# Planned order of the adjacency contractions: each unit below the diagonal contracted as soon as it is turned, none kept back behind the degrees

**Profile.** One profiled execution on the slowest core, in us unless ns is written; L12 is line 12 of the kernel. 1 busy time (PEld: TensorE's weight loads), 2 busy tenths in 40 slices (PEclk: granted clock), 3 DMA queues, 4 the chain that ended last, 5 costly groups with the idle time before them and its releaser, 6 DMA issues. The chain is left out here.

```text
span 1650.7 us, 13568 instructions
## 1 busy us (share of the span) xinstructions
PE 1209.4 (73%) x3106; PEld 570.4 (35%) x3106; DVE 1128.7 (68%) x1364; ACT 701.1 (42%) x2961; POOL 916.6 (56%) x1210
## 2 busy tenths in 40 slices
PE   2115217256387397499499688999999999996698
PEld 1112113122143243244244334444444444442454
DVE  5453666667678778698669836887777677765644
ACT  3443444445455545545535501544444444435111
POOL 1021142424445556576558736899999999964002
PEclk9998658668789699699799898999999999997589
DMA  8996999989989989999869957898898988957555
GB/s 303 408 332 224 349 298 326 332 274 329 341 256 328 310 248 313 284 256 295 241 181 292 292 169 230 261 278 272 258 280 267 279 266 269 272 163 173 100 130 151
DMA packets 244016, 438.65 MB, mean 266 GB/s; under 512 B 88264, under 2 KB 138568, under 8 KB 243936
## 3 DMA queue, kind: packets, MB, share of 16 engines
q0 software_dynamic: 148992, 273.76, 57.0%
q1 hardware_dynamic: 94944, 164.03, 30.3%
HBM read 415.69 MB, written 20.97 MB: 265 GB/s over the span
## 5 line engine op out<-in xcount | busy, mean ns | idle before, releaser
L1479 POOL DMA_DIRECT2D raw<-in_adj x1024 | 729.1, 719 | 563.2 <-DVE part_n L1060 236.7
L678 PE MATMUL acc<-turned,store 128*128 128x512 f32 x2048 | 930.5, 611 | 64.0 <-DVE turned L1045 57.4
L1045 DVE STREAM_TRANSPOSE turned<-raw 128x2048 f32<-128x2048 f32 x256 | 585.4, 2295 | 196.3 <-PE acc L678 196.3
L678 PEld LDWEIGHTS acc<-turned,store 128*128 128x128 f32 x2048 | 400.0, 197 | 573.4 <-issue 535.0
L907 ACT ACTIVATE x_in<-raw 128x256 f32<-128x256 f32 x576 | 232.2, 404 | 350.2 <-DMA raw<-in_adj 262.1
L1064 DVE TENSOR_REDUCE part_c<-raw 128x3 f32<-128x768 f32 x144 | 135.6, 941 | 104.2 <-DMA raw<-in_adj 103.1
L973 ACT ACTIVATE turned<-turned,neg_mx 128x64 f32<-128x64 f32 x512 | 170.3, 338 | 19.6 <-POOL turned L1522 19.5
L1060 DVE TENSOR_REDUCE part_n<-raw 128x1 f32<-128x1024 f32 x112 | 132.2, 1205 | 57.5 <-DMA raw<-in_adj 57.5
L716 PE MATMUL bank_d<-mid,row_st 128*128 128x4 f32 x32 | 7.9, 352 | 222.1 <-DVE nat L1118 222.1
L903 ACT ACTIVATE x_in<-raw 128x1024 f32<-128x1024 f32 x112 | 118.3, 1056 | 89.9 <-DMA raw<-in_adj 85.5
L907 ACT ACTIVATION_READ_ACCUMULATOR x_in<-raw 128x1 f32 x576 | 107.4, 186 | 0.0
(11 more groups left out here) (212 smaller groups left out, 815.5 us busy)
## 6 DMA issues: line engine op xcount, KB each, us to landing
raw<-in_adj POOLq DMA_DIRECT2D x1024, 256.0 KB, 6.3
raw<-in_adj SPq DMA_DIRECT2D x112, 1024.0 KB, 10.0
sw_dram<-turned SPq DMA_DIRECT2D x64, 256.0 KB, 4.6
raw<-sw_dram SPq DMA_DIRECT2D x64, 256.0 KB, 7.1
store<-in_x SPq DMA_DIRECT2D x32, 128.0 KB, 11.3
x_in<-in_x SPq DMA_DIRECT2D x16, 256.0 KB, 5.3
out_x<-turned POOLq DMA_DIRECT2D x16, 256.0 KB, 5.0
store<-in_L_ffn_hy_in_w SPq DMA_DIRECT2D x9, 256.0 KB, 13.3
```

Of the source, the lines that this page charges most:

```text
L678: ins = pe.matmul(acc[b][:, :], support(u.J)[:, w, :], columns(u)[:, w, :], start=(u.first and w == 0), stop=(u.last and w == NW - 1), ski ...
L1045: dve.transpose(columns(u)[:, :, p.r * PR:(p.r + 1) * PR].rearrange("p w (u q) -> p u w q", q=Q), raw[:, p.slot, :].rearrange("p (u w q) - ...
L1479: pool.dma_start(raw[Q * a:Q * (a + 1), p.slot, :], src).then_inc(g_in[p.slot], 16)
```

**Old kernel.**

| what | value |
|---|---|
| median of 3 runs | 1652.44 us (1648.03 to 1654.14) |
| profiled execution: its time, its span | 1652.47 us, 1650.7 us |
| mean granted TensorE clock | 0.884 |
| TensorE (PE) busy | 1209.4 us, 73% |
| VectorE (DVE) busy | 1128.7 us, 68% |
| PE L678, the contractions | 930.5 us in 2048 MATMULs |
| DVE L1045, the turning | 585.4 us in 256, 2295 ns each |
| PE idle before L716, until DVE nat L1118 | 222.1 us in 8 waits |
| DVE idle before L1045, until PE acc L678 | 196.3 us in 63 waits |

**Computes.**

```python
def gnn(x, adj, W):                       # x here is the layernorm of the input
    A_hat = adj + jnp.eye(8192)
    d = jnp.sum(A_hat, axis=1) ** (-0.5)
    support = x @ W.T
    return relu((d[:, None] * A_hat * d[None, :]) @ support)

x = x + gnn(layernorm(x), adj, L0_gnn_W)
x = x + ffn(layernorm(x))                 # slice-attention block: softmax weights, a small mixer, back
```

**Modification.** In the loop over a block row, every unit with J < K is put into TensorE's order at once, together with everything that waits before it. Before, one waiting unit stayed back; at the end of a row this one came after the row's degrees. The other two edits swap terms around the lists `held_before` and change a branch under `K - 2 in HELD`; both lists are empty here.

```diff
             if J < K:
                 order.waiting.append(u)
                 order.waiting += carried
                 carried = []
+                while order.waiting:
+                    order.contract()
             elif J == K:
                 diagonal.append(u)
-            while len(order.waiting) > 1:
-                order.contract()
         first.append(row)
         order.degrees(K, weights)
         if K < blocks - 2:
 
-            order.waiting += held_before + diagonal
+            order.waiting += diagonal + held_before
             while order.waiting:
                 order.contract()
@@
             if K - 2 in HELD:
-                at.setdefault(4, []).append(K - 2)
+                at.setdefault(8, []).append(K - 2)
```

**After the run.** Run time went down by 2.4%.

The changed kernel takes 1611.35 us (median of 4 runs, 1606.72 to 1613.65) against 1650.24 us of the kernel before (4 runs, 1646.5 to 1654.14): a ratio of 0.9761, 95% interval 0.9726 to 0.9795. The profiled execution took 1612.1 us with a span of 1610.4 us. The instructions and the bytes are the same as before; VectorE, ScalarE, GpSimd and the load queue have the same programs. On TensorE the place of eight products at each row end differs, and in row 1 also that of the first unit: it now stands ahead of the last two transposes of the weights (L691).

A forecast was written before the change was run, and what follows sets the result against it. At row ends no throughput was taken as the bound: engines wait for one another in a ring. Row 7's 11.8 us, row 6's 8 to 11 and rows 1 to 5's 8 to 12 gave about 30 us: 1622 us, range 1609 to 1638.

The forecast's parts named there:

- The mechanism: At each row end: the kept-back unit runs in TensorE's idle time ahead of the degrees, freeing its buffer; about 30 us.
- Row 7's end: After row 7's degrees: TensorE restarts some 11.8 us earlier, and all of it counts, TensorE being almost always busy afterwards.
- Row 6's end: Row 7's first unit is turned 11 us earlier; with TensorE, VectorE and loads nearly full, 8 to 11 us count.
- Rows 1 to 5: Row ends bound by loads: of VectorE's 28.0 us of waits on contractions, 8 to 12 us were counted as gain.
- is a backlog that comes back: Rows 1 to 5: part of the loads' pauses returns later, so only 8 to 12 of 28.0 us count.
- The degrees aren't delayed: At the row ends: TensorE's idle time ahead of the degrees is longer than the moved unit takes (8.58 us): no delay.
- The way to the other side: Loads at 0.9 or more of the DMA engines absorb every shift; time stays about 1652 us; chance within 0.5%: 0.07.

**Why the prediction was right, and which term was too small.**

The forecast was 1622 us, about 30 us faster, within 1609 to 1638; measured were 1611.35 us and 38.9 us. The mechanism was right; the sum came out 9 us short, two thirds of it in one term, and the time lies only 2.4 us inside the fast end of the range.

**The main cause.** At each row end one unit (half a block, transposed or "turned" by VectorE into one of three buffers) stood behind the degrees in TensorE's order, though it had been turned long before (20 us before its contraction at the end of row 7). TensorE idled until the degrees' inputs were there (13 to 17 us at the last two row ends), and only then contracted it; its buffer was the one that the next unit needed, so VectorE's turning, and behind it the loads, waited too. Contracted ahead of the degrees, the unit runs in that idle time. With the change at the ends of rows 1 to 5 alone the kernel was 16.1 us faster, at the end of row 6 alone 12.4, of row 7 alone 11.9; together 40.4, which agrees with the 38.9 us of the whole within the noise.

**Two prices, and at the last two row ends they were run in series.** With eight products of the same shape put back behind the degrees, and the buffer free, the kernel took 1627.6 us, 16.2 more than after the change. With VectorE made to wait for these products as well it took 1656.1 us, 28.5 more again. So, put back in this order, the held buffer cost more than the work. The hold is a wait for that very work, so it wasn't priced without it, and the two prices together are 5.5 us more than the kernel before took. At the ends of rows 6 and 7 the kernel before paid work, then turning, then restart, one after another: TensorE restarted 16.32 us after the start of row 7's degrees, 4.42 us after the change, 12.28 us with the work back and 17.0 us with both back. At the ends of rows 1 to 5 TensorE had the diagonal units to go on with, and only VectorE and the loads stood.

**Row 7's end, forecast 11.8 us: right.** Alone it brought 11.9 us, and the second pass, in which TensorE was taken to be almost always busy to the softmax tail, gave little or nothing back (from the degrees to the end 704.3 us before, 693.4 after; 691.9 with the change at this end alone).

**Row 6's end, forecast 8 to 11 us: at most a little small.** It brought 12.4 us (95% interval 9.9 to 17.2). The discount was for TensorE, VectorE and loads all being nearly full in row 7, but from the degrees of row 6 to those of row 7 they weren't. Before, TensorE was busy for 118.0 of 136.9 us, VectorE for 108.1, and the DMA engines' share was 0.86; it rose to 0.96. Before, and then after (length; busy time of TensorE, its weight loads, VectorE, ScalarE, GpSimd; granted clock; DMA share; GB/s):

```profile
809.46:946.39 136.93, 118.03 (x271) 53.20 (x271) 108.10 (x107) 66.37 (x314) 90.82 (x129) 0.91 0.86 243
```

```profile
791.82:917.02 125.20, 115.56 (x270) 52.55 (x271) 108.16 (x108) 66.53 (x316) 90.55 (x129) 0.95 0.96 269
```

**Rows 1 to 5, forecast 8 to 12 us: this term was too small.** The step was that of VectorE's 28.0 us of waits on contractions a part "is a backlog that comes back", and some two thirds were taken off for it. With the change at these row ends alone the waits fell to 6.8 us, by 21.2, and the kernel was 16.1 us faster. The traces show that the discount was right at two row ends and wrong at three. All times in us, "changed" being the kernel with these five row ends alone changed:

| from the degrees of this row to the next | 1 | 2 | 3 | 4 | 5 |
|---|---|---|---|---|---|
| VectorE's waits on contractions, before | 3.4 | 5.3 | 4.7 | 6.9 | 7.6 |
| the same, changed | 0 | 0 | 0 | 2.4 | 4.4 |
| VectorE's waits on loads, before | 32.7 | 25.6 | 19.3 | 18.0 | 8.9 |
| the same, changed | 36.5 | 25.8 | 23.9 | 15.3 | 6.0 |
| length, before | 108.0 | 110.5 | 111.0 | 120.2 | 120.1 |
| length, changed | 108.4 | 105.6 | 110.8 | 112.7 | 113.6 |

After the ends of rows 1 and 3 the waits did come back, as waits on loads, and nothing was gained; after those of rows 2, 4 and 5 they didn't, and 4.9, 7.5 and 6.5 us were gained. The kernel with the whole change shows the same pattern; where these row ends stayed as before, in the kernels with row 6 or row 7 alone changed, the lengths repeat to within 1.8 us. What tells the two kinds of row end apart is open. That the loads stood isn't enough: after the end of row 5, which gained, their issue waited 7.77 us for the turning before and 1.41 us changed (the lines below), but after that of row 3, which didn't, it was 8.07 and 3.30 us.

```profile
704.10 2.84 POOL L1479 DMA_DIRECT2D raw<-in_adj  x4 [7.77 <-DVE turned L1045]
```

```profile
687.33 2.83 POOL L1479 DMA_DIRECT2D raw<-in_adj  x4 [1.41 <-DVE turned L1045]
```

**"The degrees aren't delayed": not so in row 1.** There the change also puts the first unit ahead of the last two transposes of the weights, which ScalarE copies out between its row sums. TensorE waits 11.73 us for that unit, ScalarE 8.89 us for the transposes, and the degrees of row 1 come 2.2 to 3.0 us later after those of row 0 than before, in all four kernels with the change at that row end. That took back part of what the ends of rows 2, 4 and 5 brought, and the forecast had no term for it. The chain is read from the trace after the change; a kernel with these two transposes back in front wasn't run.

```profile
162.01 9.97 PE L678 MATMUL acc<-turned,store 128*128 128x512 f32 x16 [11.73 <-DVE turned L1045]
```

```profile
172.45 0.60 ACT L913 ACTIVATE late<-bank_d 128x512 f32<-128x512 f32 x1 [8.89 <-PE bank_d L691]
```

**The way to the other side, "the loads absorb every shift": not seen.** The five row ends in the rows with the fullest loads brought 16.1 us together, the two late ones 12.4 and 11.9 us. Its premise, a DMA share of 0.9 or more "in most slices", was a little off: 20 of the 40 slices before show it.

The Trainium skill, in "Perfetto Trace Analysis", section "Optimization Strategies", says that where the matmul engine idles for other engines, those that block the critical path are to be optimized. The trace agrees on whom TensorE waited for (VectorE, 222.1 us ahead of the degrees), but nothing on VectorE was made faster here (1128.7 us busy before, 1127.3 after): the gain came from the order of TensorE's own work.

**What to carry to other kernels.**

When an engine works through a fixed order, look at its longest waits and ask which finished inputs stand behind the waiting instruction: work that is ready belongs ahead of the wait, and a buffer that it holds can cost more than the work itself. Where work, release and refill run in series, price the place by the time from the wait's end to the restart: at the last two row ends it shrank by 11.2 and 11.9 us, and 12.4 and 11.9 us were gained. In a stage whose loads are nearly full, neither write off waits that stop the issue of loads nor count them in full: here those after two row ends brought nothing and those after three about their full length, and nearly the same waits one unit later cost half as much. Check, too, what else the moved work now stands ahead of.

**What the runs showed of the hardware that was not expected.**

The added products put TensorE back by less than their 9.5 us at the end of row 7, in part because they ran through the time of the low clock. Stretches from the degrees on, of the kernel after and then of the kernel with the products put back and the buffer free (busy time of each engine with its instructions, then TensorE's granted clock, DMA share, GB/s):

```profile
917.00:921.40 4.40, 3.13 (x14) 3.06 (x14) 4.40 (x3) 0.18 (x1) 2.99 (x5) 0.50 1.06 290
921.40:951.00 29.60, 29.56 (x64) 13.06 (x65) 11.27 (x9) 0.00 (x0) 14.47 (x22) 0.93 0.84 236
```

```profile
933.00:942.40 9.40, 9.40 (x19) 4.16 (x19) 2.93 (x4) 0.18 (x1) 5.12 (x8) 0.74 1.07 291
942.40:970.00 27.60, 27.60 (x67) 12.29 (x66) 9.80 (x6) 0.00 (x0) 11.00 (x16) 1.00 0.58 168
```

After 6.64 us of idle time and the small matmuls of the degrees, the granted clock is at 0.50, the 1.2 GHz level, and the next 64 MATMULs take 29.74 us with a mean clock of 0.93; behind the added products the clock is at 1.00, the 2.4 GHz level, and they take 27.63 us. So 2.1 us of the products' time came back. Another 1.3 us ran in the time for which TensorE otherwise stood, and the 64 MATMULs ended 5.75 us later after the start of the degrees (39.91 us against 34.16). The Trainium skill, "TensorE: Matmul & The Clock Gate", section "What's actually happening", says that an idle array is gated to half of its clock and that activity releases it; the rows agree.
